# Layer 1's second pass: the sums of an older unit between the turns of a unit's one-hots and the products with them

## The chip, the cores and the metric

The program runs on one core of a Trainium2 chip. Its engines are TensorE (PE in the profile, PEld for its weight loads), VectorE (DVE), ScalarE (ACT), GpSimd (POOL) and the queue of SyncE (SP) that issues transfers; a "q" behind an engine's name (PEq, PEldq, DVEq) marks instructions of its sequencer. The metric is the device time of one execution in microseconds (us), as a median over runs; lower is better.

## The reference

Four graph layers over 6250 nodes and 100000 edges, the edges sorted by `dst`; each layer adds to x what it makes of relu(layernorm(x)). The change is in layer 1, whose message part is, with `row` = src and `col` = dst:

```python
edge_features = jnp.concatenate([node_features[row], node_features[col], edge_attr], axis=-1)
messages = jax.nn.softplus(edge_features @ W1 + b1) @ W2 + b2
aggregated = jax.ops.segment_sum(messages, row, num_segments=node_features.shape[0])
```

## The kernel before, in words

Edges are worked on in tiles of 128. A tile and a block of 128 nodes that it touches make a pair; H = 5 pairs make a unit, V = 6 units an iteration. Layer 1 goes over the edges twice. Its first pass (`edges`, lines 787 to 819) makes for every edge the part of the sum under softplus that hangs on `dst` and on the edge itself, and scatters these rows to `messages` in DRAM, in the order of `src`. The second pass reads them back in that order; it is the pass that the change touches. It has ITERS1 = 28 iterations of 6 units, 168 units in all.

The steps of a unit n of the second pass, each with its engine:

- SP, `message_rows` (L420): five loads of 128 rows from `messages` into one of six ring slots (`ring1`, parts of `rows`, `mrow` and `pay`).
- DVE, `take_payload` (L1613, L1614): from the loaded rows, which node of the block each edge goes to (`key`).
- POOL, `one_hots1` (L576): five 128x128 one-hots (`hot1`, in `onehot`, `edge`, `dst_rel` and `src_idx`).
- PE, `turn_hot` (L849): the **turns**, five transposes of the one-hots into PSUM.
- ACT, `turned_hot` (L1148, L1149): two copies of the turned one-hots to SBUF (`turned`), which raise `s_hot_turned`.
- PE, `add_own` (L862): the **products**, five matmuls of the turned one-hots with the nodes' own part `Hn`. Which block of `Hn` is known at run time only: L855 loads five block numbers into registers first.
- DVE, `add_pre` (L1620, L1622): adds the products to the rows, raises `s_sum1`.
- ACT, `soft_tail` (L1125 to L1127): log(1 + exp(-|x|)).
- DVE, `soft` (L1627): max(x, 0) plus that, raises `s_soft`.
- PE, `sum_up1` (L874): the **sums**, five matmuls of the one-hots with the finished rows into one of two halves of PSUM 0 to 3.
- DVE, `add_up1` (L1601): adds these to the accumulators; it too loads block numbers first (L1407).

No planner sets the order: each engine runs its own steps in the order in which its `messages1` writes them, and semaphores join them. In a round u an engine's steps belong to units of different age, by a lag. On DVE and on ACT the rounds are

```python
((take_payload, 0), (add_pre, 2), (soft, 3), (add_up1, 4))   # DVE
((turned_hot, 1), (soft_tail, 2))                            # ACT
```

On PE a round has `turn_hot` and `add_own` of the unit one back and `sum_up1` of the unit three back. With n for the unit one back, these are turns n, products n, sums n-2. `sum_up1` waits for `s_soft` of its unit and for `s_acc1` of two units before; `add_own` waits for `s_hot_turned` of its unit and `s_sum1` of the unit before (its PSUM banks 6 and 7 have one buffer).

Of the kernel before, what the change touches and what calls it, by code (L numbers as in the profile page):

```python
# [41 lines left out]
V = 6  # L42
UNITS = ITERS2 * U
ITERS1 = UNITS // V
# [34 lines left out]
def repeat(eng, times, body, *tallies, peel=1, begin=0):  # L79

    peel += begin
    for k in range(begin, peel):
        before = [t.n for t in tallies]
        body(k)
    start = [t.n for t in tallies]
    per = [n - b for n, b in zip(start, before)]
    with eng.Fori(peel, times) as i:
        for t, k in zip(tallies, per):
            t.lead = (i - peel) * k
        body(i)  # L90
    for t, n, k in zip(tallies, start, per):
        t.lead, t.n = 0, n + k * (times - peel)


def first(i):
    return isinstance(i, int) and i == 0
# [13 lines left out]
def earlier(i, u, lag):  # L110

    if u >= lag:
        return i, u - lag
    return None if first(i) else (i - 1, u - lag + V)
# [7 lines left out]
def gnn_kernel(nc, x, src, dst, edge_attr_128, L0_gnn_W1, L0_gnn_b1, L0_gnn_W2, L0_gnn_b2, L0_gnn_gamma,  # L122
               L0_gnn_beta, L1_gnn_W1, L1_gnn_b1, L1_gnn_W2, L1_gnn_b2, L1_gnn_U1, L1_gnn_ub1, L1_gnn_U2,
               L1_gnn_ub2, L1_gnn_gamma, L1_gnn_beta, L2_gnn_W, L2_gnn_attn, L3_gnn_weight, L3_gnn_att, out):
    with ExitStack() as ctx:
# [85 lines left out]
        def seg_ps(h, q):  # L211

            return PS[2 * h + q // 3][:, 160 * (q % 3):160 * (q % 3) + 129]
# [18 lines left out]
        def hot_turn_ps(q):  # L232
            return PS[4 + q // 4][:, P * (q % 4):P * (q % 4) + P]

        def own_ps(q):
            return PS[6 + q // 4][:, D * (q % 4):D * (q % 4) + D]
# [172 lines left out]
        def message_rows(sp, i):  # L409

            for u in range(V):
                n = V * i + u
                _, places = nc.values_load_multi_w_load_instructions(
                    regs[96:97, bass.ds(H * n, H)], engines=[mybir.EngineType.SP], min_val=0, max_val=LASTBASE,
                    skip_runtime_bounds_check_because=IN_RANGE)
                if not first(i):
                    sp.wait_ge(s_seg1, n - V + 1)
                    sp.wait_ge(s_took, n - V + 1)
                for q in range(H):
                    sp.dma_start(ring1[u][:, q, :], messages[bass.ds(places[q], P), :]).then_inc(s_edge[u], 16)  # L420
# [222 lines left out]
        def _(pe):  # L643
# [198 lines left out]
            def turn_hot(i, u):  # L842

                n = V * i + u
                pe.wait_ge(s_oh1s, n + 1)
                if not (first(i) and u == 0):
                    pe.wait_ge(s_hot_turned, n)
                for q in range(H):
                    last = nc.tensor.transpose(hot_turn_ps(q), hot1[u][:, q, :], ident[:, :])  # L849
                last.then_inc(s_hot_turn, 1)  # L850

            def add_own(i, u):

                n, h = V * i + u, u % 2
                _, blocks = nc.values_load_multi_w_load_instructions(  # L855
                    regs[64:65, bass.ds(H * n, H)], engines=[mybir.EngineType.PE], min_val=0,
                    max_val=BLOCKS - 1, skip_runtime_bounds_check_because=IN_RANGE)
                pe.wait_ge(s_hot_turned, n + 1)
                if not (first(i) and u == 0):
                    pe.wait_ge(s_sum1, n)  # L860
                for q in range(H):
                    last = nc.tensor.matmul(own_ps(q), tw[:, (h * H + q) * P:(h * H + q + 1) * P],  # L862
                                            Hn[:, bass.ds(blocks[q], 1), :].rearrange("p a f -> p (a f)"),
                                            start=True, stop=True)
                last.then_inc(s_own, 1)

            def sum_up1(i, u):

                n, h = V * i + u, u % 2
                pe.wait_ge(s_soft, n + 1)  # L870
                if not (first(i) and u < 2):
                    pe.wait_ge(s_acc1, n - 1)
                for q in range(H):
                    last = nc.tensor.matmul(seg_ps(h, q), hot1[u][:, q, :], ring1[u][:, q, 0:129],  # L874
                                            start=True, stop=True)
                last.then_inc(s_seg1, 1)

            def messages1(i):
                for u in range(V):
                    for of, lag in ((turn_hot, 1), (add_own, 1), (sum_up1, 3)):  # L880
                        at = earlier(i, u, lag)
                        if at:
                            of(*at)
            repeat(pe, ITERS1, messages1)
            turn_hot(ITERS1 - 1, V - 1)
            add_own(ITERS1 - 1, V - 1)
            for u in (V - 3, V - 2, V - 1):
                sum_up1(ITERS1 - 1, u)


# [383 lines left out]
        def _(dve):  # L1274
# [163 lines left out]
            def sum0(i, counts=iota, tpos=tpos):  # L1438
                block_rows(ohp, R * i, R, counts)
                for (_, h), before in halves(i):  # L1440
                    one_hots(h, dst_rel[:, bass.ds(R * i + h * H, H)], s_oh0, counts)
                    if before:
                        sum_blocks(*before, s_seg0, s_acc0, 0)
                place(i, tpos)
# [99 lines left out]
            def edges(i):  # L1544
                for (_, h), before in halves(i):
                    if not first(i):
                        dve.wait_ge(s_turn, 2 * i + h - 1)
                    one_hots(h, dst_rel[:, bass.ds(R * i + h * H, H)], s_oh1, counts0)
                    if before:
                        messages_of(*before)  # L1550
# [496 lines left out]
```

## Time and profile before

| | |
|---|---|
| median of 3 runs | 5349.62 us (5347.13 to 5350.31) |
| the profiled execution | 5351.85 us, of which the span is 5350.0 us |
| busy share of the span | POOL 66%, DVE 57%, PE 54%, PEld 45%, ACT 26% |
| mean granted TensorE clock | 0.723 of full speed |
| the second pass of layer 1 | from 2546 to 3218 us of the span |

The span runs from the first to the last instruction of the profiled execution. Busy shares are means over stages with different limits, so the stage of the change is read by itself. An idle time stands with the instruction that ended it and names its releaser. A granted clock of 1.00 is TensorE's level of 2.4 GHz, 0.50 that of 1.2 GHz.

### The profile page before, as it was taken

What the parts mean: (1) busy time and instruction counts of PE and PEld (TensorE: products, weight loads), DVE (VectorE), ACT (ScalarE), POOL (GpSimd) and SP (SyncE); (2) the same over time, 40 slices, a digit from 0 to 9 for tenths busy, and PEclk for the clock granted to TensorE, in tenths of its full rate; (3) what the DMA queues carried; (4) which work ended last, traced back from release to release, by engine and by line L of the source; (5) the groups of instructions that cost most, each with busy time, mean ns of one, the idle gap of its engine ahead of it and who ended that gap; (6) DMA issues with size and microseconds to landing.
All of it is one profiled execution on the core that took longest, in us unless ns stands there. A gap on an engine that the chain in (4) does not pass through costs nothing.

```text
span 5350.0 us, 88993 instructions
## 1 busy us (share of the span) xinstructions
PE 2878.0 (54%) x17803; PEld 2401.4 (45%) x17804; DVE 3030.8 (57%) x8947; ACT 1403.7 (26%) x3758; POOL 3512.4 (66%) x4307
## 2 busy tenths in 40 slices
PE   5655455540666666665777774225555555435540
PEld 1444444440366656665677674214444444324430
DVE  6665555558422222222677776436666666649995
ACT  1000000001222222221677773313333333331110
POOL 1677777770177777777888880047777777557763
PEclk7776666665898898888999997555555555558875
DMA  2111121110033333333333330232222222200001
GB/s 62 39 51 52 52 52 52 52 52 8 22 101 99 99 99 99 100 99 88 87 85 84 85 82 0 27 62 52 50 50 51 51 50 50 36 29 3 3 3 37
DMA packets 368363, 301.41 MB, mean 56 GB/s; under 512 B 89220, under 2 KB 326484, under 8 KB 367814
## 3 DMA queue, kind: packets, MB, share of 16 engines
q0 software_dynamic: 92960, 164.77, 12.2%
q1 hardware_dynamic: 271268, 134.99, 10.5%
q10 hardware_dynamic: 4098, 1.25, 0.1%
q8 instruction: 11, 0.18, 0.0%
q14 instruction: 26, 0.21, 0.0%
HBM read 234.29 MB, written 69.71 MB: 57 GB/s over the span
## 4 chain that ended last, share of the span: by engine, by line
PE 28%; DVE 18%; issue 18%; POOL 13%; DVEq 10%; DMA 8%; ACT 2%; SPq 1%; POOLq 1%; ACTq 0%
DVEq L1407 7%; PE PS L716 5%; POOL edge L629 5%; PE PS L862 4%; DMA messages<-mrow,pidx 4%; PE PS L874 3%; POOL messages L562 3%; DMA rows<-table,idxs 3%; DVE lnp L1797 3%; PE PS L808 2%; PE PS L728 2%; PE PS L810 2%; POOL rows L527 2%; DVE onehot L1425 2%; PE PS L849 2%
## 5 line engine op out<-in xcount | busy, mean ns | idle before, releaser
L527 POOL DMA_INDIRECT rows<-table,idxs x1250 | 1195.3, 956 | 466.9 <-issue 315.4
L562 POOL DMA_INDIRECT messages<-mrow,pidx x830 | 817.0, 984 | 332.2 <-issue 245.4
L716 PE MATMUL PS<-rows,onehot 128*128 128x129 f32 x1660 | 342.0, 377 | 462.2 <-DMA rows<-table,idxs 285.3
L716 PEld LDWEIGHTS PS<-rows,onehot 128*128 128x128 f32 x1660 | 301.7, 276 | 488.1 <-issue 348.4
L527 POOL DMA_INDIRECT mrow<-table,idxs x420 | 401.1, 955 | 116.0 <-issue 114.4
L1417 DVE TENSOR_TENSOR ACC<-ACC,PS 128x129 f32 x830 | 240.7, 290 | 329.4 <-PE PS L716 212.5
L1557 DVE TENSOR_SCALAR mrow<-pay 128x10 f32 (+1 forms) x166 | 27.3, 164 | 697.0 <-DMA messages<-mrow,pidx 697.0
L795 PE MATMUL PS<-ident,onehot 128*128 128x128 f32 x830 | 219.4, 302 | 336.8 <-DVE onehot L1425 334.5
L1425 DVE TENSOR_TENSOR onehot<-PS,dst_rel 128x640 f32<-128x640 f32 x474 | 386.1, 815 | 14.2 <-PE PS L838 1.5
L629 POOL DMA_INDIRECT edge<-table,idxs x306 | 294.6, 963 | 86.5 <-issue 77.6
L862 PE MATMUL PS<-Hn,turned 128*128 x1680 | 232.4, 286 | 164.4 <-ACT turned L1149 162.7
L1797 DVE SCALAR_TENSOR_TENSOR lnp<-iota,dst_rel,BT 128x128 f32<-128x128 f32 x845 | 293.7, 349 | 3.2 <-issue 2.4
L862 PEld LDWEIGHTS PS<-Hn,turned 128*128 128x128 f32 x1680 | 201.2, 192 | 203.8 <-issue 203.8
L795 PEld LDWEIGHTS PS<-ident,onehot 128*128 128x128 f32 x830 | 124.7, 150 | 366.6 <-issue 195.2
L1660 DVE SCALAR_TENSOR_TENSOR ACC<-ACC,small,PS 128x129 f32 x168 | 58.7, 349 | 394.5 <-issue 392.0
L838 PE MATMUL PS<-rows,onehot 128*128 128x129 f32 x840 | 210.2, 436 | 115.9 <-ACT rows L1223 63.3
L838 PE MATMUL PS<-mrow,onehot 128*128 128x129 f32 x840 | 210.1, 436 | 103.4 <-issue 56.5
L838 PEld LDWEIGHTS PS<-rows,onehot 128*128 128x128 f32 x840 | 186.6, 330 | 139.0 <-issue 139.0
L1083 ACT ACTIVATE ACC<-ACC 128x6656 f32<-128x6656 f32 x1 | 5.8, 5761 | 908.2 <-DVE ACC L1465 908.2
L838 PEld LDWEIGHTS PS<-mrow,onehot 128*128 128x128 f32 x840 | 186.7, 331 | 126.3 <-issue 126.3
L1214 ACT ACTIVATE small<-PS 128x1 f32<-128x1 f32 x168 | 28.9, 172 | 791.7 <-PE PS L942 791.7
L808 PE MATMUL PS<-WA,rows 128*128 128x128 f32 x830 | 214.7, 351 | 24.0 <-issue 23.8
(459 smaller groups left out, 8369.1 us busy)
## 6 DMA issues: line engine op xcount, KB each, us to landing
edge<-in_edge_attr_dram SPq DMA_DIRECT2D x830, 64.0 KB
rows<-table,idxs POOLq DMA_INDIRECT x1250
rows<-messages SPq DMA_DIRECT2D x280, 66.0 KB
mrow<-messages SPq DMA_DIRECT2D x280, 66.0 KB, 1.9
pay<-messages SPq DMA_DIRECT2D x280, 66.0 KB, 1.9
messages<-mrow,pidx POOLq DMA_INDIRECT x830
mrow<-table,idxs POOLq DMA_INDIRECT x420, 2.5
edge<-table,idxs POOLq DMA_INDIRECT x306, 2.3
```

Source lines behind the costliest of these rows:

```text
L527: nc.gpsimd.indirect_dma_start(rings[h // 2][:, j % R, 0:width], None, table[:, :], bass.IndirectOffsetOnAxis(idxs[:, j:j + 1], 0)).then_i ...
L562: nc.gpsimd.indirect_dma_start(messages[:, :], bass.IndirectOffsetOnAxis(pidx[:, j:j + 1], 0), mrow[:, j, :], None, bounds_check=E - 1, oo ...
L629: nc.gpsimd.indirect_dma_start(g8[:, j, :], None, table3[:, :], bass.IndirectOffsetOnAxis(idxs[:, j:j + 1], 0)).then_inc(s_row3[k], 16)
L716: last = nc.tensor.matmul(seg_ps(h, q), onehot[:, h * H + q, :], rows[:, h * H + q, 0:129], start=True, stop=True)
L795: nc.tensor.transpose(turn_ps(q)[:, 0:P], onehot[:, h * H + q, :], ident[:, :])
L808: nc.tensor.matmul(pre_ps(h, q), turned_by[h][:, (2 * q + 1) * P:(2 * q + 2) * P], W1c, start=True, stop=False)
L838: last = nc.tensor.matmul(seg_ps(h, q), onehot[:, h * H + q, :], (rows, mrow)[u // 2][:, h * H + q, 0:129], start=True, stop=True)
L862: last = nc.tensor.matmul(own_ps(q), tw[:, (h * H + q) * P:(h * H + q + 1) * P], Hn[:, bass.ds(blocks[q], 1), :].rearrange("p a f -> p (a ...
L1407: return nc.values_load_multi_w_load_instructions(regs[reg_row:reg_row + 1, bass.ds(at, H)], engines=[mybir.EngineType.DVE], min_val=0, ma ...
L1417: last = v.tensor_tensor(to, to, seg_ps(h, q), ALU.add)
L1425: v.tensor_tensor(onehot[:, h * H:h * H + H, :], counts[:, 0:P].unsqueeze(1).to_broadcast([P, H, P]), keys.unsqueeze(2).to_broadcast([P, H ...
L1797: done(v.scalar_tensor_tensor(lnp[:, q, :], iota[:, 0:P], src_relS[:, bass.ds(H * n + q, 1)], BT[:, bass.ds(blocks[q], 1), :].rearrange("p ...
```

## The change

On PE alone, the sums of unit n-2 move from behind the products of unit n to between its turns and its products. At the end of the pass one unit's sums move ahead of the last products in the same way. Nothing is added or taken away, and the other engines' programs are the same.

```diff
             def messages1(i):
                 for u in range(V):
-                    for of, lag in ((turn_hot, 1), (add_own, 1), (sum_up1, 3)):
+                    for of, lag in ((turn_hot, 1), (sum_up1, 3), (add_own, 1)):
                         at = earlier(i, u, lag)
                         if at:
                             of(*at)
             repeat(pe, ITERS1, messages1)
             turn_hot(ITERS1 - 1, V - 1)
+            sum_up1(ITERS1 - 1, V - 3)
             add_own(ITERS1 - 1, V - 1)
-            for u in (V - 3, V - 2, V - 1):
+            for u in (V - 2, V - 1):
                 sum_up1(ITERS1 - 1, u)
```

PE's program inside the loop before, from the last product of one unit to the first of the next (L862 ISA computes an address from a loaded block number; a MATMUL row stands for a weight load and the products with it):

```order
L862 ISA
L862 MATMUL PS<-Hn,turned 128x128
L872 REGISTER_ALU [waits s_soft]
L874 MATMUL PS<-pay,dst_rel 128x129 [waits s_acc1]
L874 MATMUL PS<-pay,dst_rel 128x129 x4
L845 REGISTER_ALU
L849 MATMUL PS<-ident,onehot 128x128 [waits s_hot_turned,s_oh1s]
L849 MATMUL PS<-ident,onehot 128x128 x4
L855 ISA
L855 TENSOR_LOAD regs
L862 ISA [waits s_sum1,s_hot_turned]
L862 MATMUL PS<-Hn,turned 128x128
```

The load of the block numbers (L855) stands behind the turns, and no wait for `s_soft` stands between it and the products.

The same place in the changed kernel:

```order
L862 ISA
L862 MATMUL PS<-Hn,turned 128x128
L845 ISA
L849 MATMUL PS<-ident,onehot 128x128 [waits s_hot_turned,s_oh1s]
L849 MATMUL PS<-ident,onehot 128x128 x4
L872 REGISTER_ALU [waits s_soft]
L874 MATMUL PS<-pay,dst_rel 128x129 [waits s_acc1]
L874 MATMUL PS<-pay,dst_rel 128x129 x4
L855 ISA
L855 TENSOR_LOAD regs
L862 ISA [waits s_sum1,s_hot_turned]
L862 MATMUL PS<-Hn,turned 128x128
```

The wait for `s_soft` and the sums have moved ahead of the load, the waits of the products and the products.

The end of the pass on PE in the changed kernel, behind the loop's branch:

```order
L849 MATMUL PS<-ident,src_idx 128x128 [waits s_hot_turned,s_oh1s]
L849 MATMUL PS<-ident,src_idx 128x128 x4
L874 MATMUL PS<-mrow,edge 128x129 [waits s_acc1,s_soft]
L874 MATMUL PS<-mrow,edge 128x129 x4
L855 TENSOR_LOAD regs
L862 ISA [waits s_sum1,s_hot_turned]
L862 MATMUL PS<-Hn,turned 128x128
```

Before, the two rows of `mrow,edge` stood behind the five products of the last unit, ahead of the sums of the last two units, which stay there.

## Rows read from the trace of the kernel before

**Rows 1.** The profile's page: busy time of each engine, share of the span, instructions
```profile
PE 2878.0 (54%) x17803; PEld 2401.4 (45%) x17804; DVE 3030.8 (57%) x8947; ACT 1403.7 (26%) x3758; POOL 3512.4 (66%) x4307
```

**Rows 2.** Busy time by stretch: stretch, length, busy time and records per engine, PEclk, DMA
```profile
2545.00:3220.00 675.00, 510.32 (x4175) 471.09 (x4175) 505.82 (x1660) 479.69 (x838) 563.63 (x834) 1.00 0.35 83
...
1480.00:2515.00 1035.00, 684.29 (x4792) 631.50 (x4791) 280.62 (x636) 217.89 (x480) 814.85 (x955) 0.90 0.34 99
...
2650.00:2750.00 100.00, 76.00 (x625) 70.19 (x625) 76.18 (x251) 71.48 (x125) 84.43 (x126) 1.00 0.36 85
```

**Rows 3.** The chain that ended last, 2902 to 2909: start us, us, what
```profile
2903.22 1.38 PE PS L862 x10
2904.60 1.12 PE PS L874 x10
2905.72 0.56 PE PS L849 x5
```

**Rows 4.** Timeline, 2902 to 2910.4: start us, us, engine, line, operation, [idle before]
```profile
2901.82 6.46 SPq L420 DMA_DIRECT2D mrow<-messages  x10
...
2903.22 1.38 PE L862 MATMUL PS<-Hn,turned 128*128 x10 [1.02 <-ACT turned L1149]
...
2904.43 1.28 PE L874 MATMUL PS<-mrow,edge 128*128 128x129 f32 x10
...
2904.64 0.69 DVE L1620 TENSOR_TENSOR pay<-pay,PS 128x512 f32<-128x512 f32 x1 [0.34 <-PE PS L862]
...
2905.44 0.82 DVE L1627 SCALAR_TENSOR_TENSOR pay<-pay,lnp 128x640 f32<-128x640 f32 x1
...
2905.55 0.71 PE L849 MATMUL PS<-ident,onehot 128*128 128x128 f32 x5
...
2906.38 0.60 ACT L1148 ACTIVATE turned<-PS 128x512 f32<-128x512 f32 x1 [1.13 <-PE PS L849]
...
2906.87 0.27 ACT L1149 ACTIVATE turned<-PS 128x128 f32<-128x128 f32 x1
...
2907.28 1.38 PE L862 MATMUL PS<-Hn,turned 128*128 x10 [1.02 <-ACT turned L1149]
...
2908.15 0.16 DVE L1614 TENSOR_SCALAR payS<-mrow 128x10 f32 x1
...
2908.49 1.28 PE L874 MATMUL PS<-pay,dst_rel 128*128 128x129 f32 x10
...
2908.70 0.69 DVE L1620 TENSOR_TENSOR rows<-rows,PS 128x512 f32<-128x512 f32 x1 [0.39 <-PE PS L862]
```

**Rows 5.** Who waited for whom, 2545 to 3220: us in total, times, longest
```profile
PE PS L862 <- ACT turned L1149: 162.7, 167, 2.4
```

**Rows 6.** PE's sequencer by line: count, ns min/median/max, first and last start us
```profile
L855 PEldq TENSOR_LOAD <-regs x168: 583/1233/1250, 2543.7 to 3212.8; - x168
...
L855 PEldq TENSOR_LOAD <-regs x3: 1235/1236/1237, 2900.6 to 2908.3; - x3
...
L855 PEldq TENSOR_LOAD <-regs x1: 587/587/587, 2912.3 to 2912.3; - x1
...
L872 PEldq EVENT_SEMAPHORE  x85: 51/51/51, 2561.9 to 3221.8; - x85
L872 PEldq ALU_OP  x81: 32/32/32, 2566.0 to 3204.3; - x81
...
L872 PEldq ALU_OP  x1: 32/32/32, 2907.8 to 2907.8; - x1
...
L862 PEldq FUSED_REGOPS  x5: 46/46/46, 2907.2 to 2907.7; - x5
...
L860 PEldq EVENT_SEMAPHORE  x167: 51/51/51, 2549.4 to 3214.1; - x167
```

**Rows 7.** Groups of instructions, 2546 to 3218, POOL's one-hots
```profile
L576 POOL TENSOR_SCALAR edge<-iota,key 128x128 f32<-128x128 f32 x280 | 185.8, 682 | 32.1 <-DVE payS L1614 30.2
```

**Rows 8.** Timeline of PE, 3800 to 3808 (layer 2, PEclk 0.50)
```profile
3801.88 2.49 PE L838 MATMUL PS<-rows,onehot 128*128 128x129 f32 x10 [1.27 <-issue]
```

## The prediction

> **What bounds the kernel now.** The time is 5349.62 us (median of 3); the sum is made against the profiled execution, 5351.85 us, a span of 5350.0 us and 1.85 us around it, 2.2 us over that median. By the busy shares no engine fills the whole span: POOL has 66%, DVE 57%, PE 54% [rows 1]. So I went to the stage that the change edits, 2545 to 3220 us. PE is busy 510 of its 675 us at a granted clock of 1.00, which is 2.4 GHz [rows 2]. In the steady middle, 100 us hold 625 matmul records [rows 2]. A unit has 25 of them (ten for the products, ten for the sums, five for the turns), so a unit takes **4.00 us**, and 168 units make the stage's 672 us.
>
> Next I read the chain that ended last, inside this stage [rows 3]. It goes through no DMA, POOL or DVE: products 1.38, sums 1.12, turns 0.56, then through ACT's two copies and back to the products. In the timeline the turns of a unit end at 2905.55 + 0.71 = 2906.26, ACT copies from 2906.38 to 2907.14, and the products start at 2907.28 after 1.02 us of idle PE [rows 4]. That hole, 162.7 us in all [rows 5], is where the change puts the sums.
>
> Then the question is when the sums may start. PE's sums of unit n-2 need `s_soft`, that is DVE's L1627 of unit n-2. DVE's round is add_pre of unit n-1, soft of unit n-2, add_up1 of unit n-3. So that L1627 stands behind L1620 and L1622 of unit **n-1**, which wait for the products of unit n-1. In the timeline: products 2903.22, DVE L1620 at 2904.64, L1627 from 2905.44 to 2906.26 [rows 4]. Before the change nobody is in a hurry for that signal; the sums that need it run only behind the next products, at 2908.49.
>
> **The change, part by part.** It adds and removes no instruction; it moves five sums (ten records) per unit, on PE alone.
>
> *What goes.* The wait of the products for ACT. The copies end 0.88 us after the turns (2907.14 against 2906.26) [rows 4]; behind sums that start at 2906.4 at the earliest they are covered.
>
> *What comes.* The order closes a loop of one unit: products n-1, add_pre n-1, soft n-2, sums n-2, products n. Its pieces:
> - products' start to add_pre's start: 2904.64 - 2903.22 = 1.42 us [rows 4];
> - add_pre's start to soft's end: 2906.26 - 2904.64 = 1.62 us [rows 4];
> - soft's end to the next products' start. The sums themselves take 0.14 (an engine's end to PE's start, as 2907.14 to 2907.28) + 1.12 [rows 3, 4] = 1.26 us.
>
> There is a second thing in that last piece. The products need five block numbers in registers, read by a TENSOR_LOAD (L855) on PE's sequencer. Its median over 168 units is 1.233 us; of the four units in a row that I took, three have 1.235 to 1.237 and one 0.587 [rows 6]. Before, the load starts at 2908.3, while products and sums still run, and ends near 2909.5 [rows 6], in the shadow of the sums, turns and copies. Now it stands behind the sums in program order, and the wait for `s_soft` is an instruction of the sequencer (L872: 85 EVENT_SEMAPHORE and 81 ALU_OP, 166 in all [rows 6]), not only a condition on a matmul. So the load can start only after soft's end. From that wait to the load lies between 0 and 0.5 us (2907.8 to 2908.3, with the turns' issue between, which is no longer there [rows 6]); I take 0.3. From the load's end to the first products lies at least 0.1 (first address operation 2907.2, weights 2907.28) and L860's 0.05 [rows 4, 6]; I take 0.25, at most 0.4. So after a long load the piece is 0.3 + 1.23 + 0.25 = 1.78 us (ends 1.33 and 2.13), 0.5 us longer than the sums that should cover it.
>
> Long loop: 1.42 + 1.62 + 1.78 = 4.82 us. Loop with a short load: the sums decide, and products straight behind them save the 0.10 by which products after idle time are longer (1.38 against 1.28 [rows 4]): 1.32 + 1.62 + 1.26 = 4.20 us. Three to one: **4.67 us** a unit instead of 4.00, +0.67. Of 168 units the first few wait for their loads anyway; 165 x 0.67 = **+110 us**.
>
> The Trainium skill, page "Perfetto Trace Analysis", section "Per-engine timelines", has a TensorE instruction pushed into a hardware wait queue, after which the sequencer is free for the next one; if the wait for `s_soft` sat there, the load would run ahead and each unit would take 4.20 us, +33 us. The same section has a sequencer-only instruction wait on the sequencer itself, and the separate rows of L872 are of that kind, so the trace speaks for the second. The page "DMA: Bandwidth & Descriptors", section "Latency and other measured facts", gives such a load a floor of some 600 ns; the short ones here agree (0.587), the median of 1.233 does not, and by the floor the sum would again be +33.
>
> *What lies beside.* The turns (0.71 us) run right behind the products and end with soft's end (both 2906.26 [rows 4]): covered, and if DVE's pair were shorter they and the copies would be late next. DVE is done with its round at 2908.31 and idles 0.39 us before the next L1620 [rows 4]; with 0.67 more per unit it idles 1.06. POOL's one-hots cost 5 x 0.68 = 3.4 us a unit [rows 7], and SP issues the ten tile loads of two units in 6.46 us [rows 4]; both fit in 4.67. The sums also free the slots of the ring for SP and POOL no later in the round than now. The last units (one sum moved ahead of the last products) are worth under 2 us.
>
> Sum: 5351.85 + 110 = 5462 for the profiled execution, so **5460 us** for a median. Ends: loop 4.20 in every unit, +33, 5383 us; long loops of 1.42 + 1.62 + 2.13 = 5.17, mean 4.93, +153, 5503 us.
>
> **Rivals.**
> 1. *The load stays hidden* (wait in the matmul queue, or loads at 0.59). Loop 4.20, **5383 us**. For it: PE's sequencer is seen ahead of the array now (load at 2908.3 inside the products). Against: L872's own rows.
> 2. *The clock falls too.* PE would stand idle longer in each round, some 1.5 us in one piece where it has 1.02 now. In the stage before, where PE also stops for other engines, the granted clock averages 0.90, in the present stage 1.00 [rows 2]. Ten records of the sums' kind take 2.49 us at the lower level, 1.2 GHz, instead of 1.28 [rows 4, 8], so products and sums add 1.2 each: the loop is 1.42 + 1.2 + 1.62 + 0.14 + 2.3 = 6.7 us. A mean of 0.90 is a fifth of the time there: 4.67 + 0.2 x 2.0 = 5.07, 1.07 over the present, x 165 = +177 us, **5525 us**. The Trainium skill, "TensorE: Matmul & The Clock Gate", says that activity releases the throttle and idling brings it back, which speaks against the change in that direction alone.
> 3. *Faster: the hole is really filled.* If soft n-2 were done before the turns end, sums would run in the 1.02 us of idle PE, and the round would be DVE's own work, 4.06 - 0.39 = 3.67 us: -0.33 x 165 = -54, **5295 us**. It decides at 2906.26, the turns' end. Now soft ends at just that time, but it hangs on the products before by 1.42 + 1.62, and the loop with its sums gives 4.20 even when the load costs nothing, more than 4.00. Only a soft that doesn't queue behind add_pre could do it.
> 4. *No difference*: the loop's pieces would have to be 0.2 us shorter than their rows add up to, with no load exposed, 5350 us.
>
> **How the numbers follow.** Main case (load exposed, clock full) 0.73; rival 1 has 0.12, rival 2 0.09, rival 3 0.03, rival 4 0.03. The range of 8 in 10 goes from rival 1's 5383 to 5520, over the sum's own upper end of 5503 and up to rival 2. A measurement of this kernel tells 0.2%, 11 us, from no change: faster 0.03, same 0.03, slower 0.94.
>
> **What would show it.** Right: in the timeline PE idles some 1.5 us in front of L874 until DVE's L1627, again some 0.5 us between L874 and L862 in three units of four, L855's load starts just after L1627's end, ACT no longer releases L862, 25 records per 4.67 us, PEclk 1.00. Rival 1: L862 straight behind L874 in every unit. Rival 2: PEclk under 1 between 2550 and 3330 us. The prediction is wrong if L874 starts without waiting for L1627 or if the stage ends before 3240 us.

## The result, and the profile after

| | before | changed |
|---|---|---|
| median | 5349.97 us (5347.13 to 5358.75, 4 runs) | 5489.26 us (5481.21 to 5496.48, 4 runs) |
| ratio to before | | 1.0255 [1.0241, 1.0269] |
| profiled execution | 5351.85 us, span 5350.0 | 5487.55 us, span 5485.7 |
| mean granted clock | 0.723 | 0.726 |

The change costs 139 us; the forecast was 110, and 5489 lies inside its range of 5383 to 5520. Behind line 885 the changed kernel's lines are one higher: before's L1620 is L1621 here, L1627 is L1628, L1148 is L1149; PE's L849 to L874 keep their numbers.

The busy line of the changed kernel's page answers to [rows 1]:

```profile
PE 2928.0 (53%) x17803; PEld 2426.8 (44%) x17804; DVE 3033.3 (55%) x8947; ACT 1403.7 (26%) x3758; POOL 3474.4 (63%) x4307
```

The counts are the same to the last instruction; PE's busy time has grown by 50 us and that of its weight loads by 25. The stage of the change by stretch, against [rows 2]:

```profile
2546.00:3348.00 802.00, 554.76 (x4162) 490.37 (x4162) 506.12 (x1657) 478.16 (x835) 525.96 (x830) 0.98 0.30 70
2650.00:2750.00 100.00, 69.11 (x511) 61.09 (x510) 64.04 (x210) 59.85 (x105) 64.04 (x103) 0.97 0.31 70
```

The same 4,160 or so matmul records now take 802 us where they took 675, and 100 us of the steady middle hold 511 where they held 625. From the first products' weights to the last, worked out from the trace, the stage is 803.2 us and was 671.1: 132 of the 136 us between the two profiled executions lie in it. And the clock is no longer quite full: 0.98 over the stage.

The timeline of the changed kernel, two units at full clock (start us, us, engine, line, operation, idle before), answers to [rows 4]:

```profile
2901.57 0.95 DVE L1628 SCALAR_TENSOR_TENSOR rows<-rows,lnq 128x640 f32<-128x640 f32 x1
...
2902.57 1.38 PE L874 MATMUL PS<-rows,onehot 128*128 128x129 f32 x10 [1.30 <-DVE rows L1628]
...
2904.28 1.38 PE L862 MATMUL PS<-Hn,turned 128*128 x10 [0.32 <-issue]
...
2905.49 0.71 PE L849 MATMUL PS<-ident,dst_rel 128*128 128x128 f32 x5
2905.69 0.69 DVE L1621 TENSOR_TENSOR mrow<-mrow,PS 128x512 f32<-128x512 f32 x1 [1.87 <-PE PS L862]
2906.23 0.60 ACT L1149 ACTIVATE turned<-PS 128x512 f32<-128x512 f32 x1 [1.99 <-PE PS L849]
...
2906.49 0.92 DVE L1628 SCALAR_TENSOR_TENSOR mrow<-mrow,lnp 128x640 f32<-128x640 f32 x1
...
2907.46 1.38 PE L874 MATMUL PS<-mrow,edge 128*128 128x129 f32 x10 [1.26 <-DVE mrow L1628]
...
2908.68 1.28 PE L862 MATMUL PS<-Hn,turned 128*128 x10
```

Read it downwards from 2904.28. Products, then add_pre at 2905.69, soft from 2906.49 to 2907.41, and only then the sums at 2907.46, after 1.26 us in which PE had nothing to do. The sums before those, at 2902.57, start as soon as soft ends, and their products wait another 0.32 us behind them, put down to "issue". That is the register load, seen on PE's sequencer (line, engine, operation, count: ns min/median/max, first and last start), whose length over the stage answers to [rows 6]. The first row is the whole run, the next two are the two units above:

```profile
L855 PEldq TENSOR_LOAD <-regs x168: 584/1233/1244, 2542.3 to 3345.5; - x168
...
L855 PEldq TENSOR_LOAD <-regs x1: 1236/1236/1236, 2902.8 to 2902.8; - x1
...
L855 PEldq TENSOR_LOAD <-regs x1: 591/591/591, 2907.6 to 2907.6; - x1
```

The load starts 0.2 to 0.3 us behind soft's end (0.27 in the mean). The long one ends at 2904.0 and PE waits for it; the short one at 2907.6 ends inside the sums, and the products at 2908.68 follow with no gap. Who waited for whom, 2545 to 3360 us (total, times, longest):

```profile
DVE mrow L1621 <- PE PS L862: 98.9, 56, 2.9
...
PE PS L874 <- DVE mrow L1628: 71.4, 56, 1.4
PE PS L874 <- DVE pay L1628: 69.5, 55, 1.7
PE PS L874 <- DVE rows L1628: 69.4, 56, 1.3
...
PE PS L862 <- issue: 36.8, 124, 0.3
...
PE PS L862 <- ACT turned L1150: 2.8, 3, 0.9
```

The wait that the change went for is gone: 2.8 us in place of 162.7 [rows 5]. In its place PE waits 71.4 + 69.5 + 69.4 = 210.3 us for DVE's soft and 36.8 us, in 124 of 168 units, for the load.

Mean pieces of the loop, worked out from the trace over units 12 to 165 (us; a unit's products are timed from their first weights). "Long" and "short" are the units with a load of 1.23 and of 0.59:

| | products to add_pre | add_pre to soft | soft | soft's end to products | unit |
|---|---|---|---|---|---|
| before, all 154 | 1.43 | 0.80 | 0.82 | not its path | 4.01 |
| changed, long, full clock, 108 | 1.42 | 0.80 | 0.92 | 1.76 | 4.91 |
| changed, short, full clock, 36 | 1.42 | 0.80 | 0.89 | 1.21 | 4.32 |
| changed, lower clock, long 7, short 3 | 2.36, 2.42 | 0.80 | 0.82 | 1.79, 1.19 | 5.78, 5.23 |
| changed, all 154 | 1.48 | 0.80 | 0.91 | 1.62 | 4.82 |

### The profile page after: what moved, and what is told of

Read it like the earlier page. It is cut to its first block, busy times and chain, and to the rows that moved or that the text cites. A ratio compares the mean times of both kernels' runs of the same rounds, so it can differ in the third digit from the quotient of the medians.

```text
span 5485.7 us, 88993 instructions
## 1 busy us (share of the span) xinstructions
PE 2928.0 (53%) x17803; PEld 2426.8 (44%) x17804; DVE 3033.3 (55%) x8947; ACT 1403.7 (26%) x3758; POOL 3474.4 (63%) x4307
## 3 DMA queue, kind: packets, MB, share of 16 engines
q10 hardware_dynamic: 4098, 1.25, 0.1%
## 4 chain that ended last, share of the span: by engine, by line
PE 27%; DVE 21%; issue 17%; POOL 12%; DVEq 12%; DMA 8%; ACT 2%; SPq 1%; POOLq 1%; ACTq 0%
DVEq L1408 9%; PE PS L716 5%; POOL edge L629 5%; PE PS L862 4%; PE PS L874 4%; DMA messages<-mrow,pidx 4%; POOL messages L562 3%; DMA rows<-table,idxs 3%; DVE lnp L1798 3%; PE PS L808 2%; PE PS L728 2%; POOL rows L527 2%; PE PS L810 2%; DVE onehot L1426 2%; DVE ACC L1663 1%
## 5 line engine op out<-in xcount | busy, mean ns | idle before, releaser
L862 PE MATMUL PS<-Hn,turned 128*128 x1680 | 238.1, 291 | 39.6 <-issue 36.8
L576 POOL TENSOR_SCALAR edge<-iota,key 128x128 f32<-128x128 f32 x280 | 185.4, 683 | 99.8 <-PE PS L874 92.2
L576 POOL TENSOR_SCALAR onehot<-iota,key 128x128 f32<-128x128 f32 x280 | 177.8, 655 | 101.0 <-DVE payS L1615 75.5
L862 PEld LDWEIGHTS PS<-Hn,turned 128*128 128x128 f32 x1680 | 210.0, 199 | 63.7 <-issue 63.7
```

Source lines behind the costliest of these rows:

```text
L576: last = nc.gpsimd.tensor_scalar(hot1[u][:, q, :], iota[:, 0:P], key[:, u * H + q:u * H + q + 1], None, ALU.is_equal)
```

## The experiments

The theory: the loop products, add_pre, soft, sums, products decides; within it the sums' place is harmless for units old enough, the register load costs what of it the sums don't cover, and the rest of the excess over 4.67 is the clock and a longer soft. Each kernel ran beside the kernel before on the same chip; ratios are to those runs.

| | median us | ratio |
|---|---|---|
| e1_load_first | 5408.61 | 1.0104 [1.0088, 1.0121] |
| e2_sums_older | 5327.27 | 0.9948 [0.9931, 0.9964] |
| e3_soft_first | 5345.14 | 0.9989 [0.9980, 0.9999] |
| e4_two_loads | 5746.55 | 1.0736 [1.0716, 1.0756] |
| e5_before_two_loads | 5358.71 | 1.0010 [1.0000, 1.0019] |
| e6_two_loads_filler | 5697.47 | 1.0646 [1.0628, 1.0664] |
| e7_waits_swapped | 5487.99 | 1.0251 [1.0234, 1.0269] |
| e8_before_older | 5782.25 | 1.0814 [1.0796, 1.0832] |
| e9_filler | 5462.70 | 1.0209 [1.0195, 1.0223] |
| e10_abs_later | 5479.06 | 1.0234 [1.0220, 1.0248] |
| e11_before_older_adds | 5389.07 | 1.0072 [1.0056, 1.0087] |

### The load ahead of the wait: e1_load_first

The changed order, with the five block numbers loaded before `sum_up1` instead of behind it; `own_blocks` is the load, taken out of `add_own`.

```diff
...
+                    own, old = earlier(i, u, 1), earlier(i, u, 3)
+                    if own:
+                        turn_hot(*own)
+                        blocks = own_blocks(*own)
+                    if old:
+                        sum_up1(*old)
+                    if own:
+                        add_own(*own, blocks)
...
```

> The changed order, with PE's load of the block numbers put ahead of the wait for soft (turns, load, sums, products). Theory (a loop of one unit through DVE's soft, with the register load exposed behind it): the load hides behind the wait, every unit becomes like the units with a short load now, 4.32 us in the profile after, instead of 4.81 in the mean; (4.81 - 4.32) x 165 = 81 us less than 5489, so about 5408 us, still 58 us over the kernel before because the loop through soft remains. Rival A (sums in front of the products simply delay them by their own 1.12 us, whatever they wait for): no change from 5489. Rival B (the load was the whole cost): back to about 5350.

Measured 5408.61. Of the 139 us some 81 are gone, the stage's clock is 1.00, and units with long and short loads are now alike, 4.33 us each, with 1.20 from soft's end to the products. So the load behind the wait is worth some 80 us here, the lower clock that came with it included, and what stays is the loop itself with its sums. The PE rows of its timeline show it: sums, then products with no gap, but still 1.3 us of idle PE in front of the sums.

```profile
2904.55 1.38 PE L878 MATMUL PS<-pay,dst_rel 128*128 128x129 f32 x10 [1.33 <-DVE pay L1637]
2905.76 1.28 PE L866 MATMUL PS<-Hn,turned 128*128 x10
2906.88 0.71 PE L849 MATMUL PS<-ident,onehot 128*128 128x128 f32 x5
2908.94 1.38 PE L878 MATMUL PS<-pay,src_idx 128*128 128x129 f32 x10 [1.35 <-DVE pay L1637]
```

### Sums of a unit one older: e2_sums_older

The changed place, with the sums of a unit whose soft was done a round before.

```diff
-                    for of, lag in ((turn_hot, 1), (sum_up1, 3), (add_own, 1)):
+                    for of, lag in ((turn_hot, 1), (sum_up1, 4), (add_own, 1)):
...
```

Behind the loop, too, one unit's sums stand ahead of the last products.

> The changed order, but the sums between turns and products are those of a unit one older (lag 4 instead of 3), whose soft was done a round before. Theory: the loop is open, the sums run at once in the gap that ACT's copies leave, the load hides again, and the round falls to what DVE and SP's loads need, 3.7 to 3.9 us: (4.007 - 3.85) x 165 = 26 us under the kernel before, 5315 to 5335 us. Rival A (place of the sums): they still stand ahead of the products, so about 5489. Rival C (ring slots freed a unit later make SP's loads late): DMA waits appear on DVE and the time is over 5350.

Measured 5327.27: faster than before by 0.5% (interval 0.4 to 0.7), so the place of the sums is not the fault, only their age in it. Unit 3.86 us, clock 1.00. PE's rows and then the waits of the stage (2545 to 3200 us):

```profile
2903.25 0.77 PE L849 MATMUL PS<-ident,edge 128*128 128x128 f32 x5 [0.90 <-POOL edge L576]
2903.86 1.28 PE L874 MATMUL PS<-rows,onehot 128*128 128x129 f32 x10
2905.02 1.38 PE L862 MATMUL PS<-Hn,turned 128*128 x10
2907.11 0.77 PE L849 MATMUL PS<-ident,dst_rel 128*128 128x128 f32 x5 [0.71 <-POOL dst_rel L576]
```

```profile
PE PS L849 <- POOL onehot L576: 40.6, 54, 1.2
DVE ACC L1602 <- PE PS L874: 38.8, 71, 1.3
DVE BT L1602 <- PE PS L874: 35.8, 79, 0.7
...
DVE key L1614 <- DMA rows<-messages: 28.6, 47, 1.2
```

Turns, sums and products run in one piece, ACT's copies lie under the sums, and what is late next are POOL's one-hots, the sums for DVE's add_up1 and the tiles' loads, 29 to 41 us in each row of these.

### Soft ahead of add_pre: e3_soft_first

The changed order on PE, and on DVE soft of unit n-2 before add_pre of unit n-1, so that the loop is opened on the other side.

```diff
-                    for of, lag in ((take_payload, 0), (add_pre, 2), (soft, 3), (add_up1, 4)):
+                    for of, lag in ((take_payload, 0), (soft, 3), (add_pre, 2), (add_up1, 4)):
```

> The changed order on PE, and on DVE soft of unit n-2 ahead of add_pre of unit n-1 instead of behind it. Theory: the loop of one unit runs through soft only because it queues behind add_pre, so with the two exchanged it is open, and the unit falls from 4.81 us to DVE's own round; there the load of block numbers for add_up1 (1.18 us in three units of four) loses soft as its cover, which I put at 4.0 to 4.15 us a unit: 5345 to 5375 us. Rival A (place of the sums on PE): 5489 as with the change.

Measured 5345.14, at the low edge: 144 us below the changed kernel, level with before. Unit 4.00 (4.18 with a long load, 3.48 with a short one), clock 1.00. The load is still exposed (1.76 us from soft's end to the products), but soft no longer waits behind the products. It waits for ACT:

```profile
2904.66 0.82 DVE L1628 SCALAR_TENSOR_TENSOR pay<-pay,lnq 128x640 f32<-128x640 f32 x1 [0.81 <-ACT lnq L1128]
2905.40 0.68 DVE L1621 TENSOR_TENSOR rows<-rows,PS 128x512 f32<-128x512 f32 x1
```

### A second load, with and without cover: e4_two_loads, e5_before_two_loads

The block numbers are loaded twice, the first two of them used from the first load; once in the changed order (e4), once in the order before (e5).

```diff
+                _, early = nc.values_load_multi_w_load_instructions(
+                    regs[64:65, bass.ds(H * n, H)], engines=[mybir.EngineType.PE], min_val=0,
+                    max_val=BLOCKS - 1, skip_runtime_bounds_check_because=IN_RANGE)
...
+                blocks = list(early[:2]) + list(blocks[2:])
```

> The changed order with a second load of the same five block numbers next to the first. Theory: both stand between soft and the products, so a unit grows by the load's own time, 1.24 us in three units of four and some 0.6 in the fourth: 1.08 x 165 = 178 us over 5489, about 5665 us. If the load were hidden behind the sums or behind DVE's work: 5489 with at most 20 us more.

> The kernel before, with the same second load. Theory: there the load ends 1.6 us ahead of the products in units with a long load, in the shadow of the sums, turns and ACT's copies, and a second one of 1.24 us still fits: 5350 us, at most 8 more. If a load cost PE its time wherever it stands: 178 us more, about 5528 us.

The same instruction costs 257 us in the changed order. In the order before it costs 2 by the medians; the interval of the ratio goes from 0 to 10 us, and the stage of its profile grew by 6. In e4's units at full clock it costs what was expected: long 6.16 (+1.25 on 4.91), short 4.82 (+0.50 on 4.32), three to one 5.83, which is 1.07 over the changed kernel's 4.76 at full clock, x 165 = 177 us. The other 80 are the clock. 102 of the 154 units touch the lower level, and the mean of all is 6.39. The stretch of e4:

```profile
2560.00:3560.00 1000.00, 651.30 (x3925) 582.05 (x3925) 467.69 (x1570) 448.91 (x785) 462.13 (x785) 0.83 0.23 53
```

So the price of the load was right, and the expectation for e4 missed because it had the clock stay.

### Work for the idle PE: e6_two_loads_filler, e9_filler

Transposes that nobody reads are put into PE's holes: 8 ahead of the wait for soft (e9, on the changed order); those and 10 behind the sums (e6, on e4). The edit also puts the wait for `s_acc1` ahead of the transposes. The first part of it, which is all of e9:

```diff
+                if not (first(i) and u < 2):
+                    pe.wait_ge(s_acc1, n - 1)
+                for q in range(8):
+                    nc.tensor.transpose(PS[2 * h + 1][:, 320:448], hot1[u][:, q % H, :], ident[:, :])
                 pe.wait_ge(s_soft, n + 1)
```

> The run with two loads, with eight more transposes per unit in front of the wait for soft and ten behind the sums, into PSUM columns that nobody reads, so that TensorE is busy in its two gaps. Theory: of that run's 257 us over the change 178 are the load and the rest is the lower granted clock in part of the units (a unit at full clock took 6.16 us behind a long load and 4.82 behind a short one, 5.83 in the mean, against 6.39 over all): with the filler the granted clock is 1.00 in the stage and the time falls by 0.56 x 165 = 92 us to about 5655 us. Rival (the units were long for another reason): no fall, 5746 us or, if the filler doesn't fit into the gaps, more.

> The changed kernel with eight more transposes per unit in front of the wait for soft (the wait stays an instruction of the sequencer), into PSUM columns that nobody reads; they take 0.87 us of the 1.3 us that TensorE idles there. Theory: the granted clock in the stage goes from 0.98 to 1.00, the ten units at the lower clock (0.88 us longer each) become like the others, and the time falls by 9 us to about 5480 us. Rival (the transposes delay the sums): more than 5489.

The stretches of e6 and of e9:

```profile
2560.00:3500.00 940.00, 802.01 (x6628) 738.50 (x6628) 459.30 (x1543) 441.63 (x771) 448.11 (x770) 1.00 0.24 56
```

```profile
2546.00:3320.00 774.00, 676.22 (x5411) 614.06 (x5410) 498.88 (x1636) 471.51 (x824) 535.46 (x824) 1.00 0.31 72
```

With PE given work in its holes the clock is 1.00 in both, and the kernels with more instructions are the faster ones: 5697 against 5747 (e6, e4), 5463 against 5489 (e9, changed). Neither size was as expected. In e6 the ten transposes behind the sums hold up the load (it starts 0.53 us behind soft's end instead of 0.27) and the products, so units at full clock grow by 0.21 (6.37) and 0.48 (5.30), which takes back half. In e9 the fall is 27 between the medians. In its profile the stage falls by 15, from 803.2 to 788.1: some 9 of that are the ten units at the lower level (0.9 each). The other 6 are a side effect of the moved wait. By the semaphores in the traces, and other than the expectation says, the wait for soft now sits on the sums' first weight load in every unit, while in the changed kernel 81 of the 168 units have it as an instruction of the sequencer; there the load starts 0.30 us behind soft's end, against 0.23 in e9 and in the changed kernel's other units. 81 times 0.07 are 6 us. Most of the rest of the 27 lies behind the stage (8 us in the profiles), and no run here separates it.

The Trainium skill, page "TensorE: Matmul & The Clock Gate", section "What's actually happening", has activity release the throttle and idling bring it back. These runs agree: an idle PE of 1.0 us a unit (before) and of 1.3 (e1) went with 1.00, 1.5 us (changed) with 0.98, 2.2 us (e4) with 0.83, and the waits filled with transposes (0.6 us in e9, 0.9 in e6) with 1.00.

### Where the wait sits: e7_waits_swapped

The rule of a hardware wait queue, weighed in the prediction, put to a test: `sum_up1` waits for `s_acc1` first and for `s_soft` last. The aim was that its first weight load carries the late wait.

```diff
-                pe.wait_ge(s_soft, n + 1)
                 if not (first(i) and u < 2):
                     pe.wait_ge(s_acc1, n - 1)
+                pe.wait_ge(s_soft, n + 1)
```

> The changed order, with the two waits of the sums exchanged in the program: first the one for add_up1 of two units before, then the one for soft. The earlier one stands as an instruction of the sequencer, the later one on the matmul itself. Theory with a wait queue for matmuls: the sequencer passes the matmul that waits for soft and starts the load at once, so the load hides as when it was put first: 5408 us. Rival (a matmul's own wait holds the sequencer too): 5489 us.

Measured 5487.99, no change. By the semaphores in the trace the edit did the opposite of its aim: the wait for soft sits on the sums' own weight load in 29 of the 168 units, and in the other 139 the sequencer has a row of its own for it. Without the edit, in the changed kernel, it already sits on the weight load in 87 units (three of the six of an iteration, both units of the timeline above among them) and is an ALU_OP of the sequencer in 81. So the time shows that the form matters little, and the test of the rule is in the units. In the 29 here, as in the changed kernel's 87, the register load started 0.05 to 0.21 us behind the sums' first weights and never ahead of them. One of the 29, by line on PE's sequencer and on PE (first start for each):

```profile
L855 PEldq TENSOR_LOAD <-regs x1: 1232/1232/1232, 2910.4 to 2910.4; - x1
...
L874 PEld LDWEIGHTS PS<-mrow,edge x10: 186/192/192, 2910.2 to 2911.2; 128*128 128x128 f32 x10
```

The page "Perfetto Trace Analysis" of the Trainium skill, section "Per-engine timelines", has the sequencer free to take up the next instruction once a matmul or weight load is in the wait queue. By that, if the queue takes the other records of the sums too, the load would have run ahead in these units. The measurement differs, and it decides here: a wait that is not met held back the load behind it in either form. Nor does it look as if the sequencer had got through the nineteen records of the sums in between: its next instruction, the load's address operation, started 0.11 us behind soft's end in the 87 units, and just as long behind the end of the waiting ALU_OP in the 81.

### One unit older in the place before: e8_before_older, e11_before_older_adds

A control for e2: the sums one unit older, but behind the products as before (e8); and DVE's add_up1 one unit older too (e11).

```diff
-                    for of, lag in ((turn_hot, 1), (add_own, 1), (sum_up1, 3)):
+                    for of, lag in ((turn_hot, 1), (add_own, 1), (sum_up1, 4)):
...
```

```diff
-                    for of, lag in ((take_payload, 0), (add_pre, 2), (soft, 3), (add_up1, 4)):
+                    for of, lag in ((take_payload, 0), (add_pre, 2), (soft, 3), (add_up1, 5)):
...
```

> The kernel before (sums behind the products) with sums of a unit one older, as a control to the run with older sums in the new place. Theory: the chain of the kernel before (products, sums, turns, ACT's copies) doesn't hang on soft, so 5350 us, within 8. Rival D (the gain of the older sums comes from their age alone, not from the filled gap): 5327 us as there.

> The kernel before with sums of a unit one older, and DVE's add_up1 of a unit one older too. Theory for the 5782 us of the run without the second edit: there DVE's add_up1 waited in its round for sums that stood behind the products, and the next add_pre and products behind that; with add_up1 a unit older this loop is open and the time returns to the kernel before, 5350 us, within 8. Rival D2 (older sums behind the products cost something by themselves): over 5500 us.

e8 missed by 430 us: 5782.25. The expectation had looked at what the sums wait for and not at who waits for them. PE's and then DVE's rows of e8:

```profile
2907.73 2.40 PE L862 MATMUL PS<-Hn,turned 128*128 x10 [2.05 <-DVE mrow L1622]
2909.92 1.94 PE L874 MATMUL PS<-rows,onehot 128*128 128x129 f32 x10
```

```profile
2912.00 0.29 DVE L1601 TENSOR_TENSOR ACC<-ACC,PS 128x129 f32 x1 [3.78 <-PE PS L874]
...
2913.31 0.68 DVE L1620 TENSOR_TENSOR mrow<-mrow,PS 128x512 f32<-128x512 f32 x1
```

It is a loop of the same kind, closed elsewhere. add_up1 on DVE waits for sums that now run behind the products of unit n, and before ran behind those of n-1; the next add_pre stands behind add_up1 in DVE's round; the next products wait for that add_pre (L1622). PE's holes of 2 us a unit came with a clock of 0.79 over the stretch, and products of 2.40 instead of 1.38. With add_up1 one unit older (e11) the loop is open and the clock 1.00: 5389.07, 393 us less. The expectation for e11 still missed, by 39: DVE's take of a new tile then waits for its load, 54.1 and 42.2 us in the two largest rows where before's three have 3.3, 2.9 and 1.5. The two rows of e11's waits:

```profile
DVE key L1613 <- DMA rows<-messages: 54.1, 38, 2.3
...
DVE key L1613 <- DMA pay<-messages: 42.2, 36, 2.0
```

A tile's slot of the ring comes free with its sums, a unit later here; that this alone makes the loads late was not tried apart.

### What makes soft longer: e10_abs_later

Soft takes 0.82 us in every unit before and 0.91 in the mean after. The groups of that line in the two shortest and the longest tiles of the changed kernel (busy, mean ns of one), where before's six lie between 818 and 822:

```profile
L1628 DVE SCALAR_TENSOR_TENSOR pay<-pay,lnq 128x640 f32<-128x640 f32 x27 | 26.6, 987 | 0.0
...
L1628 DVE SCALAR_TENSOR_TENSOR pay<-pay,lnp 128x640 f32<-128x640 f32 x27 | 23.3, 865 | 0.0
L1628 DVE SCALAR_TENSOR_TENSOR rows<-rows,lnp 128x640 f32<-128x640 f32 x28 | 23.1, 824 | 0.0
```

One suspect was ACT's first step (the absolute value of unit n-1) beside soft of unit n-2. Here ACT starts it only behind that soft.

```diff
-                if not (first(i) and u < 2):
-                    act.wait_ge(s_soft, n - 1)
+                if not (first(i) and u == 0):
+                    act.wait_ge(s_soft, n)
```

> The changed kernel, with one wait of ACT sharpened: softplus of a unit starts only when DVE's soft of the unit before it is done, so that ACT's first step no longer runs beside soft. Theory: soft takes 0.91 us in the changed kernel against 0.82 before because it runs beside ACT's copies and first softplus step; apart from that step it falls back toward 0.82, and as it stands on the loop the time falls by up to 0.09 x 154 = 14 us, to 5475 us. Rival (soft is longer for another reason): soft stays at 0.91 and the time at 5489.

Soft stays at 0.91: the suspect falls. The median is 10 us lower; the profile shows five units at the lower clock instead of ten, and more than that is not shown. What the traces do show is a phase: where one of POOL's one-hots has 0.4 to 0.6 us left when soft starts, that is where it has just begun, soft takes 0.94 in the mean (108 units of the changed kernel; 0.92 in e1, 0.94 in e10); where it has less left, or POOL rests, 0.82 to 0.83, as in all units before. That goes together in all nine traces that have such units and was not isolated by a run of its own. It stays open what the two engines share.

## Why the prediction was right, and where it was off

- **The loop.** As forecast. Sums wait for soft, soft stands behind add_pre, add_pre for the products: the 162.7 us of waiting for ACT went to 2.8 and came back as 210.3 of waiting for DVE. That soft's place in DVE's round is what closes it is shown from two sides: a soft that is old enough (e2) and a soft ahead of add_pre (e3) both open it.
- **The load.** Right in place and size: it starts just behind soft's end, and the piece from soft's end to the products is 1.76 us (1.78 forecast). e1 prices it where it is exposed: 81 us. e4 and e5 show the cover: a second load costs 257 us in the changed order and 2 to 6 in the order before.
- **The reason for the load's wait.** Wrong for half of the units. The prediction read all 166 rows of L872 in [rows 6] as the sequencer's wait for `s_soft`. By their semaphores only the 81 ALU_OP are that; the 85 EVENT_SEMAPHORE wait for `s_acc1`, and in 87 units the wait for soft sits on the weight load, as rival 1 asked. That the load was held there as well is a fact that the prediction had no row for, and with it the size came out right by luck in these units.
- **Products to add_pre.** 1.42, as forecast; after a short load it is 1.42 too, where the sum had 1.32, of which 0.05 are made good in the next piece.
- **Soft, the mis-sized term.** The sum took "add_pre's start to soft's end" as 1.62 from [rows 4]; it is 1.71 in the mean, as soft itself takes 0.91. Over 154 units that is 14 us.
- **The clock, the other one.** The main case had 1.00, and the forecast gave the fall 0.09 as a rival of its own (5525 us). It came in a small part: 0.98 over the stage, ten of 154 units, 0.9 us each, 9 us. In e4 and e8, where PE idles 2.2 and 2.1 us a unit against the changed kernel's 1.5, it goes beyond the rival's 0.90 (0.83, 0.79).
- **The sum.** 4.67 a unit was forecast and 4.82 measured, so +133 us in the stage instead of +110. The 0.14 between them are soft (0.09) and the clock (0.06), worth 23 of the 29 us by which the forecast fell short. The other 6 lie outside the stage (the profiled executions differ by 136 us, the stages by 132) and in the spread of the runs (the medians differ by 139), and no run separates them. That the mean came out at 4.82, the forecast for a long load alone, is chance; units with a long load took 4.91.
- **The signs.** PE's holes were where they were said to be, but smaller: 1.3 us instead of 1.5 in front of the sums, 0.32 instead of 0.5 between them and the products.
- **The other rivals.** The load hidden (5383): no, and neither form of the wait hides it (e7). The hole filled (5295): the mechanism is real, but needs another soft. e2 reached 5327 that way, not 5295, since one-hots, sums and tile loads come late next. No difference (5350): no.

## What to carry to other kernels

A round's order on one engine is only right together with the rounds of its partners: before a step moves, follow its signal through everything that stands ahead of it in the other engine's round, and then follow who waits for the moved step; if either path comes back to the same engine within one unit, the sum of its pieces is the new period. A step that fills a hole must be old enough for its inputs to be ready when the hole opens: here one unit of age turned a loss of 2.6% into a gain of 0.5%. And what stands behind a wait in program order, here a register load, starts only after it, and what of it the work behind the wait doesn't cover is paid; load first, then wait.

## What the runs showed of the hardware

- PE's sequencer took up no later register load while a matmul's or weight load's semaphore was unmet (29 units of e7 and 87 of the changed kernel, the load 0.05 to 0.21 us behind the weights).
- The load of five registers has two lengths, 0.59 and 1.23 us, the short one in every fourth unit, in all these kernels.
- The granted clock was lower in the kernels with more idle PE, if not strictly in step, and unread transposes bought it back: 1.00, 0.98, 0.83 and 0.79 with 1.0, 1.5, 2.2 and 2.1 us of idle PE a unit (before, changed, e4, e8); 1.00 in e6 and e9.
- A DVE operation of 0.82 us takes up to 0.99 in the mean of one tile's groups, when one of POOL's one-hots has just begun beside it (0.94 in the mean of 108 units); not isolated.
